# Operand stacks of an attention kernel: rows written six-fold to DRAM and loaded in ten transfers; a shorter table cut; another order of the prologue

## What was changed

Each piece row is now stored as often as the stack uses it: the DRAM tensors have six rows of pieces in place of three, written by three transfers each (15 stores per batch in place of 5), and each stack half is loaded by transfers of 48 rows (10 loads in place of 36). The rows of a stack are ordered by dimension first and by product second; the table and its mask follow. The table is cut in 4 operations in place of 8 and the cut stands behind the linear part. In the prologue the 32 lead scores start ahead of the linear part, which goes to banks 4 to 6 in place of bank 3; 8 maxima stand behind the cut of k, 8 behind the cut of the far keys, 16 at the end; GpSimd's operands are interleaved and the copies of q come after them; the constant rows (`fills`) are loaded behind the trip of the leads.

```diff
-        N_STORES = 5
-        N_STACK = 2 * (len(PIECES) + 4 * len(RUNS))
+        N_STACK = 10
+        N_STORES = 5 * len(RUNS)
+        FIRST_MAXIMA = (8, 16)
+        LINEAR_AT = 12
...
+            def store_rows(to, pieces, of_keys):
+                for r, n, pq, pk in RUNS:
+                    rows = pieces[:, pk:pk + n, :] if of_keys else pieces[:, pq:pq + 1, :].broadcast_to([P, n, S])
+                    sp.dma_start(to[r:r + n].rearrange("r p q -> p r q"), rows).then_inc(pieces_stored, 16)
...
                 if first:
+                    lead_trip(b)
+                    load(fills, fills_in)
                     load(expert_loads, experts_in)
...
+                def rows_of(source, half):
+                    return source.rearrange("r (s d a) q -> s d r (a q)", s=2, d=HD)[half]
                 for s in range(2):
...
+                    rows = slice(SLOT * s, SLOT * s + MROW)
+                    sp.dma_start(qst[rows, s].rearrange("p a q -> p (a q)"), rows_of(q_dram[0], s)
+                                 ).then_inc(stacks_in, 16)
+                    sp.dma_start(kst[rows].rearrange("p a q -> p (a q)"), rows_of(k_dram[0], s)
+                                 ).then_inc(stacks_in, 16)
+                    sp.dma_start(kst_far[rows].rearrange("p a q -> p (a q)"), rows_of(k_dram[1], s)
+                                 ).then_inc(stacks_in, 16)
+                    for t in range(2):
+                        sp.dma_start(qrel[rows, HP * t:HP * (t + 1), :].rearrange("p h q -> p (h q)"),
+                                     rows_of(q_dram[1 + s], t)).then_inc(stacks_in, 16)
...
             pool.wait_ge(pool_set, POOL_SETS)
+            pool.wait_ge(masks_ready, 1)
+            pool.wait_ge(q_pieces_done, 1)
+            content_operand(0, 0)
+            content_operand(0, 1)
+            pool.wait_ge(lead_in, 16)
+            rel_operand(0, 0)
+            rel_operand(0, 1)
+            for part in range(2, N_OPS):
+                content_operand(0, part)
+                rel_operand(0, part)
             query_copies(0)
...
                 const_link(dve.tensor_copy(rel_piece, rel32))
-                const_link(dve.tensor_scalar(rel[:], rel_piece, piece_mask[:, 0:1], None, ALU.mult))
-                for piece in (1, 2):
...
+                const_link(dve.scalar_tensor_tensor(rel_rest, rel_piece, piece_mask[:, 0:1], rel32, ALU.mult, ALU.add))
+                const_link(dve.tensor_copy(rel_piece, rel_rest))
+                dve.scalar_tensor_tensor(rel[:], rel_piece, piece_mask[:, 1:2], rel_rest, ALU.mult,
+                                         ALU.add).then_inc(consts_ready, 1)
...
                 split(k_t, k_pc, k_pieces_done)
+                if first:
+                    for u in range(FIRST_MAXIMA[0]):
+                        lead_maxima(b, u)
...
+                if first:
+                    for u in range(*FIRST_MAXIMA):
+                        lead_maxima(b, u)
                 for half in range(2):
...
             prepare(0, first=True)
             hand_over(0)
-            for u in range(NL):
+            dve.wait_ge(rel_lead_ready, 1)
+            cut_table()
+            for u in range(FIRST_MAXIMA[1], NL):
                 lead_maxima(0, u)
...
             for u in range(NL):
                 lead_scores(0, [u])
+                if u == LINEAR_AT:
+                    linear_half(0, 0)
+                    linear_half(0, 1)
```

More of the change, by code:

```diff
@@ L108, in build @@
         ownb = sb("ownb", [P, HD], BF16)
-        piece_mask = sb("piece_mask", [P, 3])
+        piece_mask = sb("piece_mask", [P, 2])
         w_router = sb("w_router", [P, E])
@@ L199, in build @@
         bank = [ps[:, n, :] for n in range(8)]
-        k_dram = nc.dram_tensor("k_pieces", [2, 3, D, S], BF16, kind="Internal").ap()
-        q_dram = nc.dram_tensor("q_pieces", [3, 3, D, S], BF16, kind="Internal").ap()
+        k_dram = nc.dram_tensor("k_rows", [2, len(PIECES), D, S], BF16, kind="Internal").ap()
+        q_dram = nc.dram_tensor("q_rows", [3, len(PIECES), D, S], BF16, kind="Internal").ap()
         max_dram = nc.dram_tensor("max_rows_by_slot", [2, HP, S], BF16, kind="Internal").ap()
@@ L323, in load_for_output, with lead_trip @@
                 sp.dma_start(x_res, a["x"][bass.ds(b, 1)].rearrange("o (n p) d -> p (o n) d", p=P)).then_inc(res_in, 16)
+            def store_rows(to, pieces, of_keys):
+                for r, n, pq, pk in RUNS:
+                    rows = pieces[:, pk:pk + n, :] if of_keys else pieces[:, pq:pq + 1, :].broadcast_to([P, n, S])
+                    sp.dma_start(to[r:r + n].rearrange("r p q -> p r q"), rows).then_inc(pieces_stored, 16)
+            def lead_trip(b):
+                sp.wait_ge(lead_stored, ONE + 16 * (b + 1))
+                sp.nop(nofuse=True)
+                sp.wait_ge(rel_ready, ONE + N_OPS * b)
+                sp.dma_start(lead[:].rearrange("p a j -> p (a j)"),
+                             lead_dram.rearrange("i (r a) j -> r i (a j)", a=HP)).then_inc(lead_in, 16)
             def store_pieces(b, first=False):
@@ L330, in store_pieces @@
                 sp.dma_start(lead_dram.rearrange("i p j -> p i j"), q_lead[:]).then_inc(lead_stored, 16)
+                if first:
+                    lead_trip(b)
+                    load(fills, fills_in)
+                    load(expert_loads, experts_in)
                 sp.wait_ge(q_pieces_done, b + 1)
-                sp.dma_start(q_dram[0].rearrange("r p q -> p r q"), q_pc[:]).then_inc(pieces_stored, 16)
+                store_rows(q_dram[0], q_pc[:], False)
                 sp.wait_ge(k_pieces_done, b + 1)
[L334 to L341, removed]
+                store_rows(k_dram[0], k_pc[:], True)
+                if not first:
+                    lead_trip(b)
                 sp.wait_ge(q_copies_done, ONE + 2 * b + 2)
-                sp.dma_start(q_dram[1].rearrange("r p q -> p r q"), q_even[:]).then_inc(pieces_stored, 16)
-                sp.dma_start(q_dram[2].rearrange("r p q -> p r q"), q_odd[:]).then_inc(pieces_stored, 16)
+                store_rows(q_dram[1], q_even[:], False)
+                store_rows(q_dram[2], q_odd[:], False)
                 sp.wait_ge(far_pieces_done, ONE + b + 1)
-                sp.dma_start(k_dram[1].rearrange("r p q -> p r q"), far_pc[:]).then_inc(pieces_stored, 16)
+                store_rows(k_dram[1], far_pc[:], True)
             def load_stacks(b):
@@ L351, in load_stacks @@
                 sp.wait_ge(scores_b, ONE + KB * NG * b)
[L352 to L357, removed]
-                for s in range(2):
[L360 to L373, removed]
+                def rows_of(source, half):
+                    return source.rearrange("r (s d a) q -> s d r (a q)", s=2, d=HD)[half]
+                for s in range(2):
+                    rows = slice(SLOT * s, SLOT * s + MROW)
[8 more added lines that the diff above has]
+                                     rows_of(q_dram[1 + s], t)).then_inc(stacks_in, 16)
             def load_maxima(b):
@@ L397, in _ @@
             load(table_loads, tables_in)
-            load(fills, fills_in)
             store_pieces(0, first=True)
@@ L443, in query_copies @@
                     pool.tensor_copy(dst[:, :, parity:S:2], q_pc[:, :, parity:S:2]).then_inc(q_copies_done, 1)
[L445 to L463, removed]
+            def content_operand(b, part):
+                js = slice(part * S // HD // N_OPS, (part + 1) * S // HD // N_OPS)
+                pool.tensor_tensor(content_op[:, js],
+                                   q_pc[:, 0, :].rearrange("p (j i) -> p j i", i=HD)[:, js].unsqueeze(2).broadcast_to(
+                                       [P, S // HD // N_OPS, HP, HD]),
+                                   ownb[:].unsqueeze(1).unsqueeze(3).broadcast_to([P, S // HD // N_OPS, HP, HD]),
+                                   ALU.mult).then_inc(content_ready, 1)
@@ new lines, in rel_operand @@
+            def rel_operand(b, part):
+                js = slice(part * S // HD // N_OPS, (part + 1) * S // HD // N_OPS)
+                pool.tensor_tensor(rel_op[:, js],
+                                   lead[:, :, js].rearrange("p a j -> p j a").unsqueeze(3).broadcast_to(
+                                       [P, S // HD // N_OPS, HP, HD]),
+                                   ownb[:].unsqueeze(1).unsqueeze(1).broadcast_to([P, S // HD // N_OPS, HP, HD]),
+                                   ALU.mult).then_inc(rel_ready, 1)
@@ L481, in _ @@
             pool.wait_ge(pool_set, POOL_SETS)
+            pool.wait_ge(masks_ready, 1)
[8 more added lines that the diff above has]
+                rel_operand(0, part)
             query_copies(0)
-            pool.wait_ge(masks_ready, 1)
-            content_operands(0)
-            rel_operands(0)
             pool.wait_ge(experts_hi, 1)
@@ L492, in one_batch @@
                 query_copies(b + 1)
-                content_operands(b + 1)
-                rel_operands(b + 1)
```

(45 more changed lines are left out.)

## The program it belongs to

```python
h = layernorm(x) * (1 + ca) + sa
q, k, v = proj(h)                                # 16 heads of 8
scores = (q @ k^T + einsum('bhqd,qkd->bhqk', q, rel_emb[clip(i-j)])) / sqrt(8)
local_ctx = softmax(scores) @ v
sigma_q = elu(q) + 1
global_attn = (sigma_q @ M) / (sigma_q @ z + 1e-6)
out = (gate * local_ctx + (1 - gate) * global_attn) @ Wo.T + bo
x = x + ga * out
x = x + gb * moe(layernorm(x) * (1 + cb) + sb)   # top 8 of 32 experts, one shared
```

## Baseline

| what | before |
|---|---|
| median of 3 runs | 1257.1 us (1255.77 to 1257.37) |
| profiled execution, its own time and its span | 1257.06 us, 1255.2 us |
| TensorE busy / VectorE busy / ScalarE busy / GpSimd busy | 89% / 56% / 45% / 27% of the span |
| TensorE waiting for the loads of maxima into `qst` (8 times) | 32.1 us in total, longest 10.6 us |
| first matmul of `attend` (L1092) | at 108.9 us |
| `cut_table` on VectorE, L678 to L684 | 14.89 to 22.7 us |
| cut of k into pieces, L744 to L747, ahead of the lead scores | 25.22 to 32.2 us |
| copy of v, L793 | 4.60 us, at 52.47 us |
| 32 maxima of the prologue, L801 | about 1.2 us each, from 56.99 to about 98.5 us |
| stack loads of the second batch, L356 | issued from 171.40 to about 206 us |
| DMA share and rate, 0 to 48 us / 48 to 100 us | 0.88, 212 GB/s / 0.25, 71 GB/s |

### Its profile

The page is one execution under the profiler, slowest core; times in us unless marked ns, Lnnn a source line. Parts: engine busy times, 40 slices in busy tenths (PEclk is TensorE's granted clock), DMA queues, the critical chain, the costliest instruction groups (busy, mean ns, idle before and its releaser), DMA issues. The chain is left out here.

```text
span 1255.2 us, 34048 instructions
## 1 busy us (share of the span) xinstructions
PE 1119.8 (89%) x14724; PEld 656.6 (52%) x14724; DVE 701.7 (56%) x1311; ACT 558.7 (45%) x916; POOL 338.3 (27%) x233
## 2 busy tenths in 40 slices
PE   3286978698999999898999989898999989899998
PEld 1124742475447644575447744575447744576554
DVE  7892549453765376643775377653774467602622
ACT  2103630464327633465327634465326633465543
POOL 3700500051323223151322322151321423101433
PEclk9999995799998999899999999899998999999999
DMA  8620221022100131022201131021200231000000
GB/s 161 198 73 30 74 53 68 26 74 61 64 25 25 58 90 45 19 75 49 70 18 36 59 89 48 19 74 42 74 22 21 74 83 53 10 4 10 1 9 9
DMA packets 52021, 65.71 MB, mean 52 GB/s; under 512 B 17392, under 2 KB 46960, under 8 KB 47344
## 3 DMA queue, kind: packets, MB, share of 16 engines
q1 hardware_dynamic: 51872, 63.52, 17.8%
HBM read 44.50 MB, written 19.01 MB: 51 GB/s over the span
## 5 line engine op out<-in xcount | busy, mean ns | idle before, releaser
L557 ACT ACTIVATE probs<-ps 128x512 f32<-128x512 f32 x512 | 293.0, 598 | 192.1 <-PE ps L1099 164.6
L801 DVE TENSOR_REDUCE col_max<-ps 128x2 bf16<-128x1024 f32 x256 | 302.5, 1226 | 106.8 <-PE ps L1071 106.2
L472 POOL TENSOR_TENSOR probs<-probs,spread 128x512 f32<-128x512 f32 x128 | 163.8, 1280 | 530.2 <-DVE probs L816 491.4
L1099 PE MATMUL ps<-qrel,rel 128*128 128x32 bf16 x5120 | 210.6, 194 | 0.0
L575 ACT ACTIVATE probs<-ps 128x512 f32<-128x512 f32 x136 | 81.4, 599 | 246.5 <-PE ps L1161 246.4
L1099 PEld LDWEIGHTS ps<-qrel,rel 128*128 128x128 bf16 x5120 | 181.7, 102 | 0.0
L1092 PE MATMUL ps<-qst,kst 128*128 128x64 bf16 x2560 | 136.4, 199 | 34.3 <-DMA qst<-max_rows_by_slot 32.1
L1115 PE MATMUL ps<-probs,v_ones 128*32 128x256 f32 x2048 | 159.1, 391 | 2.2 <-ACT probs L557 1.3
L1092 PEld LDWEIGHTS ps<-qst,kst 128*128 128x128 bf16 x2560 | 103.7, 101 | 94.9 <-issue 50.8
L1194 PE MATMUL ps<-probs,wd 128*128 128x512 f32 x272 | 149.5, 638 | 0.0
L1060 PE MATMUL ps<-k_pc,content_op 64*128 64x512 bf16 x512 | 95.9, 425 | 29.5 <-DVE col_max L801 18.0
(11 more groups left out here) (163 smaller groups left out, 1213.4 us busy)
## 6 DMA issues: line engine op xcount, KB each, us to landing
qst<-q_pieces SPq DMA_DIRECT2D x96, 64.0 KB
qrel<-q_pieces SPq DMA_DIRECT2D x32, 192.0 KB
qrel<-q_pieces SPq DMA_DIRECT2D x32, 128.0 KB
q_pieces<-q_pc SPq DMA_DIRECT2D x8, 384.0 KB, 3.0
k_pieces<-k_pc SPq DMA_DIRECT2D x8, 384.0 KB, 2.7
q_pieces<-q_even SPq DMA_DIRECT2D x8, 384.0 KB, 3.2
q_pieces<-q_odd SPq DMA_DIRECT2D x8, 384.0 KB, 4.3
k_pieces<-far_pc SPq DMA_DIRECT2D x8, 384.0 KB, 5.1
```

Source lines behind the costliest of these rows:

```text
L472: pool.tensor_tensor(inner[:, n % NINNER, :], gated[:, n % NGATED, :], spread[:, n % NSPREAD, :], ALU.mult).then_inc(inner_done, 1)
L557: act.activation(probs[:, u % 2, :, q0:q0 + QG], bank[n % NT].rearrange("p (h q) -> p h q", q=QG), ACT.Exp, scale=SCORE_SCALE).then_inc(ex ...
L801: dve.tensor_reduce(col_max[:, :, u], ps[:, pair:pair + 2, :], AX_X, ALU.max).then_inc(group_maxima, 1)
L1099: last = pe.matmul(by_query[:, :, j:j + 2], rel[:, t0:t0 + P], qrel[:, :, q0:q0 + 2], start=False, stop=(j == QG - 2), skip_group_check=True)
```

## Measured

Change in run time: -1.8%.

The kernel after takes 1235.12 us (median of 4 runs, 1231.53 to 1236.65) against 1257.23 us before (median of 4, 1255.77 to 1257.38). The ratio is 0.9823, 95% interval 0.9807 to 0.9838: 22.1 us less.

A forecast was written before the change was run, and what follows sets the result against it. TensorE is busy for 89% of the span, so only its waits in the prologue and between batches can give much. Gains of 10 + 5.5 + 6.3 = 22 us, less 2 for tighter DMA, gave 1237 us, range 1229 to 1246.

The forecast's parts named there:

- VectorE's work in the prologue: Prologue: the VectorE chain that sets its end was to finish about 10 us sooner.
- The cut of q: VectorE's prologue chain: the cut, started at 22.6 us behind the table cut, could start 7.2 us sooner.
- the table cut: VectorE's prologue chain: it was to come back later at about half its 7.8 us.
- the wait for GpSimd's first operand of relative positions: Prologue: the first maxima were to wait some 3.5 us for GpSimd's relative operand.
- the two small copies: VectorE's prologue chain: two added copies were to take 0.9 us.
- 2.9 us of waits: Prologue: the two waits for TensorE's linear halves were to go, giving 2.9 us.
- collisions with GpSimd: Prologue: k cut and v copy run slow beside GpSimd; with maxima in those stretches, 8 us were to come back.
- The trips of the maxima to DRAM and back: Store to load of maxima: 5.5 us less in the first batch, 6.3 us in the second, nothing at later joints.
- The reason given: Stack loads: with 48 rows in a transfer, more engines share them and the queue is empty in time.
- The 2 us taken off for a crowded DMA in the prologue: Prologue: tighter DMA, with constants and experts ahead of doubled stores, was to cost 2 us.
- The forecast way to slower: Stack loads: fewer engines, about 59 to 90 us, some 14 us more at six joints, about 1340 us; slower: 0.08.

## Afterwards

### Why the prediction was right, and what it left out

**The main cause.** The stack loads got faster because more DMA engines share each transfer: busy shares of the 16 engines of 0.19 and 0.13 became 0.50, and the load of a batch shrank from about 59 to about 28 us. With the stores, loads and row order changed and the prologue left as it was, the kernel took 1242.9 us against 1256.2 before (ratio 0.9899), some 13 of the 22 us. With the prologue and table cut changed and the loads left as they were, it took 1262.7 us, 6.5 us more than before. The rest of the gain, about 9 us, exists only on top of the fast loads.

**VectorE's work in the prologue was to end 10 us sooner.** By the first store of maxima it ended 10.9 us sooner (99.32 to 88.40 us). The size came out by luck in part, for errors of some 6 us each way in its terms cancelled. The cut of q started 6.9 us sooner (7.2 forecast), the table cut took 4.0 us (3.9) and the wait for GpSimd's first operand of relative positions 3.4 us (3.5). But the two small copies moved into the chain took 4.2 us in place of 0.9, slow beside GpSimd, and a wait of 2.1 us behind the linear matmuls stayed, where 2.9 us of waits were to go altogether. Against that, more came back from collisions with GpSimd than the 8 us forecast: by the rows about 13.6. The operations that ran slow before, against their quick forms, cost 19.6 us (4.7 in the cut of k, 3.3 and 3.1 in the far keys, 1.1 in sigma, 3.2 in the scaling of the denominators, 4.2 in the copy of v); after, two scalings cost 5.9 us, beside the two copies named. So read, the terms add up to 9.7 us; the last 1.2 us were not traced.

**The trips of the maxima to DRAM and back were to gain 5.5 us in the first batch and 6.3 in the second.** Measured 5.5 (7.5 to 2.1 us) and 6.2 us (8.3 to 2.1), and next to nothing in the later batches, as forecast. The reason given was half right: more engines do share the loads, but not because a transfer has 48 rows. With six outermost rows in place of eight, and still ten transfers of 48 rows, the DMA share fell from 0.50 to 0.38, the first trip grew to 4.8 us, and the kernel took 1238.7 us. What counts is the outermost dimension, which the forecast did not name. The Trainium skill, in "DMA: Bandwidth & Descriptors", section "Why a DMA increments its semaphore by 16 and not by 1", says that a transfer is split over the largest number up to 16 that divides the outermost sizes of both its sides; the shares of 0.13, 0.19, 0.38 and 0.50 for 2, 3, 6 and 8 rows agree with it.

**The 2 us taken off for a crowded DMA in the prologue were right in size by luck.** The crowding was there: the first batch's stack loads went out at 61.33 us in place of 48.33. But at the first `attend` it cost nothing, since VectorE's work lasted as long as these loads. The 2.0 us were lost elsewhere, in the second batch's lead scores, which took 53.4 us from the end of `attend` to the store of the maxima in place of 51.4.

**What was left out.** The sum added the 10 us of VectorE and the 11.8 us of the trips as if each stood alone. They do not: with the slow loads the maxima were ready at 88.75 us and loaded at 115.34. It also took the queue to be empty in time for the maxima, and it is so by a hair: with GpSimd's two long subtractions for the experts' weights held back, VectorE's work ended 5.7 us sooner, and the kernel took 1235.9 us, no less, because the loads, which began 1 us later there, ran until about 90 us. The same hold on the old prologue with the fast loads gave 1237.1 us (ratio 0.9855, the whole change 0.9823), so somewhat over half of what the new order brings over the fast loads alone (0.9899) is to be had by two lines of waiting as well.

**The forecast way to slower** (transfers spread over fewer engines) did not occur. The way that was near was another: had the loads stayed slow, the prologue's part would have cost time (the 1262.7 us above).

### What to carry to other kernels

Look at the DMA share while a load runs: a share that stands at two or three sixteenths says that two or three engines carry it, and then look at the outermost dimension of the transfers first: a larger one paid here even at twice the stored bytes. The fewer transfers came with it, and what they alone are worth was not measured. Before shortening a chain, see what else ends at the same point: here a VectorE chain some 10 us shorter gave nothing, and even a loss, while the loads in the same queue ended later. And where an operation has one slow instance, look at what ends when it ends.

### What the runs showed of the hardware

Two VectorE operations that read and write SBUF, the scaling of the denominators (0.24 us) and the copy of v (0.42 us), took up to 3.7 and 4.6 us when a GpSimd operation was running, and ended within 0.3 us of that operation's end: in the kernel before the copy of v ran from 52.47 to 57.07 us beside a subtraction that ended at 56.79 us. The reductions that read PSUM did not mind: 2.36 us for two beside a subtraction (at 49.98 us, in the run with GpSimd held back and the old prologue), and 2.37 us without one. The Trainium skill, in "SBUF — State Buffer", section "SBUF: two separate sides", says that the two engines share a pair of ports, which the first to start, a GpSimd operation or a VectorE operation of certain kinds, holds for its whole instruction; the rows agree. By this reading the cost depends on when the experts' weights happen to land: with the stores, loads and row order changed alone, the kernel took 1233.9 us in one execution and about 1243 us in four, and with GpSimd's subtractions held back as well, none took over 1238.1 us. That the four had the collision is inferred from this; only the quick one was profiled.

The length of the second batch's lead scores went with TensorE's granted clock. In the profiled execution of the kernel after it stood at 0.50, the lower of its two levels (1.2 of 2.4 GHz), from 171 us on, in and after an idle stretch of 2.6 us that ended at 172.25 us; in that of the kernel before, the windows show 1.00 until 186 us and 0.50 to 0.72 from 190 to 202 us, again after 2.6 us of idling. From the end of `attend` to the store of the maxima it took 53.4 us after, 51.4 us before, and 48.4 us in the quick execution with the stores, loads and row order changed alone, whose clock stood at 0.83 or more in every 10 us there. With GpSimd held back as well it took 51.5 us, the clock at 0.50 from 190 us on; this is most of the 4.2 us between that run and the quick one. Two matmuls of the lead scores took 0.39 us together in the quick execution at 190 us and 0.61 us in the other three. Why the clock falls earlier in one than in the other was not tried; the idling alone does not tell them apart, since the quick execution idled for 2.6 us there too and its clock rose again.
